# A graph layer on one core: the index stage and the first turns in another order, and the last group's bias placed at another point

### Which function is being tuned?

```python
h = jnp.maximum(_layernorm(x), 0.0)
agg = jax.ops.segment_sum(edge_attr, dst, num_segments=50000)
h = jnp.concatenate([h, agg], axis=-1)
h = jax.nn.relu(h @ W1 + b1)
h = jax.nn.relu(h @ W2 + b2)
h = h @ W3 + b3
out = x + layer_norm(h, ln_gamma, ln_beta)
```

### What does the change do?

- ScalarE, not VectorE, copies the bounds out of PSUM (`bound_col`).
- The index stage finishes the first two tiles' rows and starts before it touches the second part. The check for windows that reach too far is done on columns of 128 partitions (`faults`) in place of one row of 589 (`too_far`), and one matrix product sums all faults.
- The later starts, the w1 split and the subtractions of tiles 1 to 4 go into the fast path's turns. The x statistics of group 0 go ahead of the branch, and those of group 1 behind the first one-hot.
- On PE the products that only keep it busy stand on both sides of the first turn of `dst`; `y_ps` is taken over one tile at a time; the turn of tiles 1 to 4 moves one turn later.
- On ScalarE b3 for the last group is placed in turn LAST, ahead of `relu_h2`, and no longer at the head of the next turn.

The core of the diff:

```diff
 
             act.wait_ge(s_ix, IX_CLEAR)
             act.activation(act_scratch[:, :], eps_col[:, :], ACT.Sqrt)
+            act.wait_ge(s_boundps, 1)
+            for k in range(TILES):
+                last = act.activation(bound_col[0:TILE_ROWS[k], k:k + 1], agg_ps[1][0:TILE_ROWS[k], k:k + 1], ACT.Copy)
+            last.then_inc(s_bound, 1)
             act.wait_ge(s_weights, 16 * WEIGHT_LOADS)
             act.activation(w1_hi[:, :, :], w1[:, :, :], ACT.Copy).then_inc(s_split, 1)
             act.activation(mean_scratch[:, 0, :], w3s[:, :], ACT.Copy, scale=-1.0 / D,
...
                 if not there(t):
                     return
-                act.wait_ge(s_owned, 1)
+                act.wait_ge(s_owned, 1 if is_first(t) else 2)
 
...
                 def turn(at):
                     ending = isinstance(at(0).g, int) and at(0).g >= LAST
-                    if ending:
+                    if is_last(at(0)):
                         place_b3(at(-1))
                     sum_squares(at(-2))
                     std_y(at(-2))
@@ -596,8 +600,14 @@
                     if not ending:
                         place_b3(at(-1))
                     copy_agg(at(1))
-                    std_x(at(3))
-                    normalise_rows(at(2))
+                    if is_first(at(2)):
+                        normalise_rows(at(2))
+                        std_x(at(3))
+                    else:
+                        std_x(at(3))
+                        normalise_rows(at(2))
+                    if is_last(at(0)):
+                        place_b3(at(0))
                     relu_h2(at(0))
                 all_turns(turn)
 
...
             dve.memset(next_f[:, :], float(N))
             dve.memset(zeros[:, :], 0.0)
             step(dve.memset(zeros_bf[:, :], 0.0))
             assert steps[0] == IX_CLEAR
-            dve.wait_ge(s_boundps, 1)
-            for k in range(TILES):
-                dve.tensor_copy(bound_col[0:TILE_ROWS[k], k:k + 1], agg_ps[1][0:TILE_ROWS[k], k:k + 1])
...
                                          ALU.min, ALU.mult)
 
             pass_blocks(0)
-            dve.tensor_tensor(falls[:, RUN - 1:RUN], dst_f[:, RUN - 1:RUN], next_f[:, :], ALU.is_gt)
-            step(dve.tensor_tensor(falls[:, 0:RUN - 1], dst_f[:, 0:RUN - 1], dst_f[:, 1:RUN], ALU.is_gt))
-            pass_blocks(1)
-            step(dve.tensor_reduce(falls_any[0:DST_PARTS, :], falls[:, :], AX_X, ALU.max))
-            assert steps[0] == IX_FALLS
-
             dve.wait_ge(s_rank, 1)
             find_rows(0, agg_ps[0])
             dve.wait_ge(s_rank, 2)
-            early, late = h1_ps[0:1, 0:EARLY], h2_ps[0:1, 0:LATE]
-            find_first_blocks(0, early)
+            find_first_blocks(0, h1_ps[0:1, 0:EARLY])
             step(find_starts(slice(0, EARLY), slice(0, EARLY)))
             assert steps[0] == IX_STARTS[0]
+            pass_blocks(1)
+            dve.tensor_tensor(falls[:, RUN - 1:RUN], dst_f[:, RUN - 1:RUN], next_f[:, :], ALU.is_gt)
+            step(dve.tensor_tensor(falls[:, 0:RUN - 1], dst_f[:, 0:RUN - 1], dst_f[:, 1:RUN], ALU.is_gt))
+            step(dve.tensor_reduce(faults[0:DST_PARTS, TILES:TILES + 1], falls[:, :], AX_X, ALU.max))
 
             dve.wait_ge(s_rank, 3)
-            find_first_blocks(1, late)
+            find_rows(1, y_ps[1])
             ends = -(SPAN + RUN_BLOCKS + 0.5)
-            dve.scalar_tensor_tensor(out=too_far[:, 0:EARLY - 1], in0=early[:, 1:EARLY], scalar=ends,
-                                     in1=start_f[:, 0:EARLY - 1], op0=ALU.add, op1=ALU.is_gt)
-            step(dve.scalar_tensor_tensor(out=too_far[:, EARLY - 1:WINDOWS], in0=late, scalar=ends,
-                                          in1=start_f[:, EARLY - 1:WINDOWS], op0=ALU.add, op1=ALU.is_gt))
-            dve.tensor_reduce(far_any[:, :], too_far[:, :], AX_X, ALU.max).then_inc(s_falls, 1)
-            dve.wait_ge(s_falls, 2)
-            step(dve.tensor_tensor(bad_i[:, :], agg_ps[1][0:1, 0:1], far_any[:, :], ALU.add))
+            dve.scalar_tensor_tensor(out=faults[:, 0:TILES - 1], in0=y_ps[1][:, TILES:2 * TILES - 1], scalar=ends,
+                                     in1=row_f[:, 0:TILES - 1], op0=ALU.add, op1=ALU.is_gt)
+            n = TILE_ROWS[TILES - 1]
+            step(dve.scalar_tensor_tensor(out=faults[0:n, TILES - 1:TILES], in0=y_ps[1][0:n, 2 * TILES - 1:2 * TILES],
+                                          scalar=ends, in1=row_f[0:n, TILES - 1:TILES], op0=ALU.add, op1=ALU.is_gt))
+            assert steps[0] == IX_FAULTS
+            dve.wait_ge(s_rank, 4)
+            dve.wait_ge(s_faults, 1)
+            step(dve.tensor_reduce(faults_any[:, :], agg_ps[1][0:1, 0:TILES + 1], AX_X, ALU.max))
+            step(dve.tensor_copy(bad_i[:, :], faults_any[:, :]))
             assert steps[0] == IX_DONE
 
-            step(find_starts(slice(EARLY, FULL_BOUNDS), slice(EARLY, FULL_BOUNDS)))
-            step(find_starts(slice(FULL_BOUNDS, GROUPS * WINS), slice(LAST_FIRST, WINDOWS)))
-            assert steps[0] == IX_STARTS[1]
-            dve.wait_ge(s_rank, 4)
-            find_rows(1, y_ps[1])
-
-
-            dve.wait_ge(s_weights, 16 * WEIGHT_LOADS)
-            dve.wait_ge(s_split, 1)
-            dve.tensor_tensor(w1_lo[:, :, :], w1[:, :, :], w1_hi[:, :, :].bitcast(F32), ALU.subtract) \
-                .then_inc(s_split, 1)
+            def find_late_starts():
+                step(find_starts(slice(EARLY, FULL_BOUNDS), slice(EARLY, FULL_BOUNDS)))
+                step(find_starts(slice(FULL_BOUNDS, GROUPS * WINS), slice(LAST_FIRST, WINDOWS)))
+                assert steps[0] == IX_STARTS[1]
+
+            find_first_blocks(1, h2_ps[0:1, 0:LATE])
             dve.wait_ge(s_consts, 1)
+            dve.wait_ge(s_bound, 1)
+
+            def split_w1():
+                dve.wait_ge(s_weights, 16 * WEIGHT_LOADS)
+                dve.wait_ge(s_split, 1)
+                dve.tensor_tensor(w1_lo[:, :, :], w1[:, :, :], w1_hi[:, :, :].bitcast(F32), ALU.subtract) \
+                    .then_inc(s_split, 1)
 
             def subtract_bounds(k):
...
                         scalar=rstd2[:, t.ring(PAIR), r:r + 1], in1=gamma_all[:, :], op0=ALU.mult, op1=ALU.mult)
                 last.then_inc(s_scaled, 1)
 
+            x_stats(Turn(0))
+            x_mean_var(Turn(0))
+
             def fast():
-                subtract_bounds(0)
-
                 def turn(at):
-                    x_stats(at(3))
+                    if is_first(at(-1)):
+                        copy_located()
+                    if not is_first(at(2)) and not is_first(at(3)):
+                        x_stats(at(3))
                     reciprocal_x(at(2))
-                    x_mean_var(at(3))
+                    if not is_first(at(2)) and not is_first(at(3)):
+                        x_mean_var(at(3))
+                    if is_first(at(3)):
+                        subtract_bounds(0)
                     reciprocal_y(at(-2))
                     negative_mean(at(2))
                     scale_y(at(-2))
@@ -848,22 +864,27 @@
                         copy_first_located()
                     make_one_hot(at(2))
                     if is_first(at(2)):
+                        x_stats(at(3))
+                        x_mean_var(at(3))
+                        split_w1()
+                    if is_first(at(1)):
                         for k in range(1, TILES):
                             subtract_bounds(k)
-                    if is_first(at(1)):
-                        copy_located()
+                        find_late_starts()
                     if is_last(at(-2)):
                         dve.wait_ge(s_out, LAST)
                         add_kept(dve, at(-2))
                 all_turns(turn)
 
             def general():
+                split_w1()
...
 
             pe.wait_ge(s_ix, IX_PAST[0])
-            rank_rows(agg_ps[0], 0)
+            rank_rows(agg_ps[0], TILE_PARTS[0], 0).then_inc(s_rank, 1)
             rank_along(h1_ps, 0)
             pe.wait_ge(s_ix, IX_PAST[1])
+            rank_rows(y_ps[1], TILE_PARTS[1], 0)
+            rank_rows(y_ps[1][:, TILES:2 * TILES], range(TILES), 1).then_inc(s_rank, 1)
             rank_along(h2_ps, 1)
-            pe.wait_ge(s_ix, IX_FALLS)
-            pe.matmul(agg_ps[1][0:1, 0:1], ones_col[:, :], falls_any[:, :], start=True, stop=True).then_inc(s_falls, 1)
-            rank_rows(y_ps[1], 1)
+            pe.wait_ge(s_ix, IX_FAULTS)
+            pe.wait_ge(s_bound, 1)
...
                 last.then_inc(s_yps, 1)
 
             def fast():
+                keep_clock_up(5)
                 turn_dst(range(0, 1), y_ps[0])
-                keep_clock_up(6)
+                keep_clock_up(3)
 
                 def turn(at):
                     if is_first(at(0)):
@@ -1036,23 +1057,26 @@
                     layer1(at(0))
                     turn_x(at(1))
                     sum_windows(at(1))
-                    if is_first(at(1)):
-                        turn_dst(range(1, TILES), y_ps[1])
```

(57 more changed lines are left out.)

### What does the profiler show before the change?

One profiled execution on the slowest core, in us unless ns is written; L12 is line 12 of the kernel. 1 busy time (PEld: TensorE's weight loads), 2 busy tenths in 40 slices (PEclk: granted clock), 3 DMA queues, 4 the chain that ended last, 5 costly groups with the idle time before them and its releaser, 6 DMA issues.

```text
span 528.0 us, 14155 instructions
## 1 busy us (share of the span) xinstructions
PE 497.5 (94%) x3184; PEld 414.3 (78%) x3185; DVE 494.1 (94%) x2013; ACT 486.6 (92%) x1675; POOL 360.5 (68%) x408
## 2 busy tenths in 40 slices
PE   3599999999999999999999999999999999999980
PEld 2478888888888888888888877888888888888860
DVE  5899999999999999999999999999999999999951
ACT  2279999999999999999999999999999999999980
POOL 5547777777777777777777767777777777777541
PEclk9999999999999999999999999999999999999995
DMA  4456666666665665665656756666666666656211
GB/s 130 113 147 193 192 186 197 198 183 180 195 186 185 192 186 183 197 188 176 197 173 189 199 172 180 190 188 184 191 186 184 187 193 183 189 183 189 92 61 37
DMA packets 102173, 91.81 MB, mean 174 GB/s; under 512 B 13160, under 2 KB 89445, under 8 KB 102084
## 3 DMA queue, kind: packets, MB, share of 16 engines
q0 software_dynamic: 15760, 51.43, 30.1%
q1 hardware_dynamic: 86324, 39.41, 26.8%
HBM read 65.19 MB, written 25.60 MB: 172 GB/s over the span
## 4 chain that ended last, share of the span: by engine, by line
ACT 39%; PE 39%; issue 15%; DVE 3%; POOL 1%; ACTq 1%; DVEq 0%; POOLq 0%
ACT squares L575 13%; PE agg_ps L992 11%; ACT x_hat L524 8%; PE h_ps L1015 7%; PE y_ps L1025 6%; ACT x_hi L536 6%; PE h_ps L1005 4%; PE x_ps L978 4%; PE h_ps L1006 4%; ACT y_ps L567 4%; PE h_ps L1007 4%; ACT std L515 3%; ACT h L558 2%; ACT h L551 2%; ACT agg_hi L544 1%
## 5 line engine op out<-in xcount | busy, mean ns | idle before, releaser
L457 POOL TENSOR_TENSOR x_keep<-x_in,beta_all 128x512 f32<-128x512 f32 x98 | 124.9, 1275 | 102.5 <-DVE neg_mean L776 99.5
L992 PE MATMUL agg_ps<-one_hot,edges 128*128 128x88 f32 (+1 forms) x1176 | 144.8, 273 | 0.0
L1025 PEld LDWEIGHTS y_ps<-w3c,h 128*128 128x128 f32 x784 | 102.5, 191 | 48.5 <-issue 46.2
L992 PEld LDWEIGHTS agg_ps<-one_hot,edges 128*128 128x128 f32 x1176 | 140.3, 193 | 0.3 <-DVE one_hot L810 0.2
L287 POOL TENSOR_TENSOR result<-result,x_keep 128x512 f32<-128x512 f32 x97 | 123.4, 1272 | 10.4 <-DVE result L829 7.7
L829 DVE SCALAR_TENSOR_TENSOR result<-y_ps,rstd,gamma_all 128x128 f32<-128x128 f32 x392 | 110.4, 344 | 0.1
L1025 PE MATMUL y_ps<-w3c,h 128*128 128x128 f32 x784 | 103.4, 275 | 1.4 <-ACT y_ps L567 1.4
L1015 PE MATMUL h_ps<-h,w2s 128*128 128x512 f32 x196 | 104.2, 613 | 0.1
L575 ACT ACTIVATE squares<-y_ps 128x128 f32<-128x128 f32 x392 | 102.9, 290 | 0.0
L575 ACT ACTIVATION_READ_ACCUMULATOR squares<-y_ps 128x1 f32 x392 | 87.7, 224 | 0.0
L524 ACT ACTIVATE x_hat<-x_in,neg_mean,rstd 128x128 f32<-128x128 f32 x196 | 85.6, 490 | 0.0
(11 more groups left out here) (108 smaller groups left out, 732.9 us busy)
## 6 DMA issues: line engine op xcount, KB each, us to landing
edges<-in_edge_attr_dram SPq DMA_DIRECT2D x588, 64.0 KB, 2.7
x_in<-in_x_dram POOLq DMA_DIRECT2D x98, 256.0 KB, 4.1
out_dram<-result POOLq DMA_DIRECT2D x97, 256.0 KB, 2.6
dst_i<-in_dst_dram SPq DMA_DIRECT2D x1, 195.3 KB
out_dram<-result SPq DMA_DIRECT2D x1, 168.0 KB
w<-in_L_gnn_W_dram SPq DMA_DIRECT2D x2, 64.0 KB, 2.3
dst_win<-in_dst_dram,row_i POOLq DMA_INDIRECT x5, 2.6
w2s<-in_L_gnn_W_dram SPq DMA_DIRECT2D x1, 64.0 KB, 2.5
```

Of the source, the lines that this page charges most:

```text
L457: pool.tensor_tensor(kept(t), x_in[:, t.ring(X_BUFS), :].rearrange("p (r f) -> p r f", r=ROWS), beta_all[:, :].unsqueeze(1).to_broadcast([ ...
L992: last = pe.matmul(sums[:, :, q:q + n], edges[:, t.ring(EDGE_BUFS), w, :], hots[:, w, :, 0:n], start=True, stop=True)
L1025: last = pe.matmul(y[:, r * P:(r + 1) * P], h2[:, t.ring(PAIR), r * P:(r + 1) * P], w3c[:, :], start=False, stop=(r == ROWS - 1), skip_gro ...
```

### How fast was the old version?

| what | before |
|---|---|
| device time, median of three runs | 529.97 us |
| device time of the profiled execution | 529.55 us |
| span of its profile | 528.0 us |
| busy PE / DVE / ACT / POOL (GpSimd) | 497.5 / 494.1 / 486.6 / 360.5 us |
| DVE's branch to the fast path | between 16.05 and 17.13 us |
| last store issued by SP (SyncE) | 517.63 us |

### What did the forecast say?

The prediction took VectorE to set the pace at the start, with only the two ends changed: 1.7 us for the start and 0.3 for the end, 2.0 us off 529.97, so 527.9 us, range 526.3 to 529.5.

### What happened to the run time?

New time over old: 0.9963, so close to no change.

| kernel | median | runs | ratio to the kernel before, 95% interval |
|---|---|---|---|
| before, beside the change | 529.83 us | 6 | |
| the change | 528.03 us (526.89 to 528.70) | 6 | 0.9963 [0.9948, 0.9977] |

The change is faster by 1.80 us between the medians; the interval of the ratio stands for 1.2 to 2.8 us. The profiled execution of the change took 528.70 us, the slowest of its six, beside 529.55 us before, so its profile shows only 0.85 us of the gain.

The account below looks back on a forecast made before the run.

Parts of the forecast that it names:

- VectorE sets the pace at the start, and moving work within its list brings little: Index stage and first turns: VectorE busy 14.44 of 15.37 us, so only work taken off it and waits closed count.
- The five bound copies, 0.41 us: Index stage: these copies leave VectorE, 0.41 us, where it waits for them and dst may already have landed.
- The wide reduction gives way to short ones: 0.3 us net: Index stage: 0.76 us reduction over 589 elements becomes short column operations; waits for PE's counts and sums leave 0.3 us.
- The branch, 0.65 us idle, now overlaps the statistics: At the branch: VectorE's 0.65 us of idleness now overlaps the statistics of group 0.
- the 2 us forecast: Start, behind the branch: x is normalised some 2 us sooner.
- The work pushed into later turns takes back about half: First turns: subtractions, late starts and the located copy, pushed later, take back about half of x's some 2 us.
- VectorE hides what they gain: First edge sums: twelve may run below 2.68 us if PE comes to them busy, but VectorE hides most of that.
- Layer 1 of group 1 near 29.6 us: First turns: this layer, at 31.32 us before, should start near 29.6 us; 1.7 us taken for the whole start.
- The end, 0.3 us: Last two turns: b3 fills part of ScalarE's 1.22 us idle time before relu_h2, still waiting for the scaling: 0.3 us.

### Why was the prediction right, and where its steps missed?

It gave 527.9 us (its own sum is 527.97) and faster; the median was 528.03 us, 1.80 us under the kernel before where 2.0 were forecast. That the total came out so close is luck: its terms missed in both directions, and the misses cancelled. The changed kernel was profiled twice, at 528.70 and 527.96 us.

The main cause of the gain is the start: VectorE takes up dst 0.7 to 1.0 us sooner, and behind that the reordering lets the first edge sums start at 18.87 and 19.50 us for 22.07; a fall of PE's clock then takes part of the lead back. By the copy of group 3's edge sums out of PSUM, where the steady turns begin, the changed kernel leads by 1.30 us in its second trace (38.39 for 39.69 us) and by 0.47 us in its first (39.22). With the whole start and the old end it was faster by 1.3 us in the times (ratio 0.9975 [0.9963, 0.9986]); with the new end alone the ratio was 0.9995 [0.9985, 1.0005]. In the times most of the start's gain hangs on the bound copies' leaving VectorE: moved alone they made the kernel before faster by 0.3 to 1.3 us, and put back in the change they cost some 1.0 to 1.3 us.

Point by point:

- *VectorE sets the pace at the start, and moving work within its list brings little.* Half right. It stays nearly full (14.31 of 15.35 us in the first turns of the change, 14.44 of 15.37 before). With VectorE's bound copies put back, so that only the reordering was left of the start, the lead at group 3 was still 0.83 us in the one trace. But the times don't bear out so much: that kernel, with the new end too, stood at a ratio of 0.9988 [0.9975, 1.0001].
- *The five bound copies, 0.41 us.* Mis-sized. VectorE takes up dst at 5.16 and 5.43 us in two traces of the change, for 6.15 before: 0.72 to 0.99 us, because the wait for PE's turned bounds went with the copies. By the end of the index stage, where the flag for the path is ready (14.38 and 13.75 us), putting them back cost 0.24 and 0.87 us (14.62). With nothing but these copies moved, the kernel before came to a ratio of 0.9985 [0.9976, 0.9994], though its one trace had no lead at group 3 (39.87 us).
- *The wide reduction gives way to short ones: 0.3 us net.* Mis-sized. With dst taken up at 6.15 us in both, the flag was ready at 14.62 us with the new order and at 14.82 before: 0.20 us. VectorE's new waits for PE, 0.58, 0.15 and 0.39 us there, ate the rest.
- *The branch, 0.65 us idle, now overlaps the statistics.* Wrong: 0.63 us of idle time remain ahead of `dst_rel`, the first subtraction behind the branch. VectorE loads the flag behind the statistics of group 0: in the first trace the load's first step is at 16.17 us, the last statistics end at 16.37, and `dst_rel` starts at 16.99. What did come sooner is what hung on the statistics: the negative mean of group 0, from which x is normalised, at 16.77 and 17.40 us for 19.86, more than the 2 us forecast.
- *The work pushed into later turns takes back about half.* About half was taken back in the second trace, and three quarters in the first, but not by that work alone. Layer 1 of group 0 led by 2.58 and 1.95 us (23.68 and 24.31 for 26.26), and 1.30 and 0.47 were left at group 3. The step that missed is that PE's speed has no term behind the first edge sums. On these sums the prediction was right that VectorE hides what they gain: they took 1.90 and 2.11 us for 2.68, and VectorE came to the next step (`agg_lo`) without a wait, at 22.86 and 23.49 us, long after they had ended. But PE now stands idle for 2.5 to 2.7 us ahead of layer 1 of group 0, and its granted clock falls to 0.50, its 1.2 GHz level; that layer takes 2.9 us for 1.6, and ScalarE's and VectorE's next steps wait for it. With eight more small products in that gap the clock stayed at 1.00, layer 1 of group 1 started at 29.03 us for 29.84, the lead at group 3 grew from 1.30 to 2.13 us, and the median was 526.71 us beside 529.21 (ratio 0.9957 [0.9940, 0.9973]). Layer 1 of group 0 also started 1.04 us sooner there. But with the bound copies put back the clock held as well, without such an early start, and layer 1 of group 1 came 12.65 us behind `dst_rel`, as with the eight products (12.66), where it came 13.48 us behind it in the change's second trace. By these traces the low clock takes back 0.83 us.
- *Layer 1 of group 1 near 29.6 us.* It was 29.84 us in one trace and 30.69 in the other.
- *The end, 0.3 us.* Right, in way and size: from the last group's copy out of PSUM to the last store's issue it was 11.40 or 11.41 us in the three traces with the old order and 11.04 to 11.06 in the seven with the new.

On the clock, the Trainium skill, "TensorE: Matmul & The Clock Gate", Part 1, says that the throttled state is the default and that activity releases it. The trace agrees in kind: 0.50 granted after 2.49 us of idleness in the first profile, and 1.00 where eight products filled most of that time.

Not settled: how much the held clock is worth in the times, as the ratio with eight products overlaps those of the change, 0.9963 [0.9948, 0.9977] and 0.9969 [0.9956, 0.9982]; with five products in the gap the median was 526.88 us (ratio 0.9942 [0.9928, 0.9957]), yet its one trace, of its slowest execution, shows the low clock. Open too is why putting the copies back also made the branch's idle time 0.44 us longer, and how often the clock falls in the executions that were not profiled. That the spread of the change's times comes from the clock is not shown: both its traces have the low clock, and they differ by 0.83 us at group 3, by 0.60 us the other way in the turns up to the last group, and by 0.48 us behind the last store.

### What carries over to other kernels?

Ahead of a full engine, look first at what it waits for at the head of its list: a copy of 0.41 us that waits for another engine held up the list behind it by 0.7 to 1.0 us here. When a change makes one engine's input early and not the other's, look at the engine that then stands idle in the gap: its granted clock behind the gap, here 0.50 after 2.49 us, shows whether part of the lead is lost again. And where a gain is 0.3%, take a second trace of the same kernel before explaining the first: here they differed by 0.83 us where the steady turns begin.

### What did the hardware show that was not expected?

- Nearly the same idle time had either outcome for PE's clock. After 1.62 us (bound copies put back) PE stayed at 1.00; after 1.66 us (five products in the gap) it ran at 0.50 from 24.3 to 27.2 us. What decided between the two was not tested.
- Early in the kernel PE can run far below its later speed while the clock's row reads 1.00. Fourteen small products took 3.52 us, 0.25 us each, and eight of the same took 1.30 us, 0.16 us each, both in stretches with 1.00. The first twelve edge sums took 1.84 to 2.69 us in ten traces, those of the second group 1.46 to 1.56 us. The Trainium skill, "TensorE: Matmul & The Clock Gate", Part 1, section "Seeing it yourself", warns that clock events in a trace have been seen to be unreliable on this chip; the durations here agree with it, as the same product took 0.25 and 0.16 us with the same reading.
- Short VectorE instructions took a microsecond beside GpSimd. `neg_mean` on 128x2 elements took 1.20 us while GpSimd added x and beta, ending with that addition (22.97 and 22.95 us in the first trace of the change), and as little as 0.13 us elsewhere; `past_first` took 0.76 us beside GpSimd's iota of 512 columns and 0.35 us clear of it. The Trainium skill, "SBUF — State Buffer", section "Who interferes with whom", says that a VectorE instruction with two SBUF inputs contends with a GpSimd instruction that reads SBUF. The first case agrees with it, since `neg_mean` reads two operands from SBUF (`mean_var` and `rstd`).
- What lies outside the changed code moves too. From the last store's issue to the end of the span it was 9.5 to 11.2 us in ten traces, without regard to the kernel, which is a spread nearly as large as the gain. From group 3's copy to the last group's copy, with the same program, it was 466.4 to 466.5 us in four traces and 467.0 to 467.2 in six. No run tells why.
